# A graph attention layer on eight cores: layer-norm centring on GpSimd, the inverse root as a power, a shorter filler, later branches

### Which function is being tuned?

```python
h = jnp.maximum(_layernorm(x, axis=-1), 0.0)      # x: 8192 x 256, f32
h2 = h @ W                                        # W: 256 x 256
s1, s2 = h2 @ attn[:256, 0], h2 @ attn[256:, 0]
e = leaky_relu(s1[:, None] + s2[None, :], negative_slope=0.2)
e = where(adj > 0, e, -9e15)                      # adj: 8192 x 8192, int32
out = x + elu(softmax(e, axis=1) @ h2)
```

### What does the change do?

- The means and variances of groups 1 to 7 are all taken by ScalarE; VectorE's bn_stats are left for six tiles of group 0.
- The centring with ReLU of groups 1 to 7 moves from ScalarE to GpSimd, one instruction per tile.
- The inverse root of all groups is one GpSimd instruction, (variance + eps) to the power -0.5, in place of the seed and the Newton steps on VectorE.
- The second row of filler goes from 22 to 14 matmuls.
- Each engine that branches at the end first waits until all outputs are stored; only SyncE did so before.

```diff
 HELD, HELD_BEFORE, HELD_BEFORE_FIRST = 5, 1, 3
 
-BY_ACT = (2, 5) + (4,) * (GROUPS - 2)
-ACT_OUTS = 4
-NORM_STEPS = 4 + 3 * NEWTON_STEPS
+BY_ACT = (2,) + (GROUP,) * (GROUPS - 1)
+ACT_OUTS = 6
+FIRST_NORM_STEPS, NORM_STEPS = 2, 1
 PACK_STEPS = 3
-WARM_FIRST, WARM_SECOND, WARM_THIRD = 12, 22, 8
+WARM_FIRST, WARM_SECOND, WARM_THIRD = 12, 14, 8
...
@@ -284,6 +282,8 @@
 
         def in_general(eng, flag, hinted, general):
 
+
+            eng.wait_ge(out_stored, 16 * OWN)
             name = f"general_{eng.engine.value}"
             eng.br_eq(flag, 0, on_true=name + "_end", on_false=name).branch_hint(hinted, "LikelyTaken")
             with nc.body(name, valid_engines=[eng.engine]):
@@ -307,11 +307,15 @@
...
-        ACT_MEASURED_IN = (((), (3,), (4,), (), (), (), (), ()),) \
-            + (((0,), (1,), (2,), (3,), (), (), (), ()),) * (GROUPS - 1)
-        MEASURED_IN = (((), (), (5,), (6, 7), (), (), (), ()),) \
-            + (((4,), (5,), (6,), (7,), (), (), (), ()),) * (GROUPS - 1)
+        ACT_MEASURED_IN = (((3,), (4,), (5,), (6, 7), (), (), (), ()),) \
+            + (((0, 1), (2, 3), (4, 5), (6, 7), (), (), (), ()),) * (GROUPS - 1)
         OWN_DOTTED_BEFORE, OWN_DOTTED_AT = (4, 5), (6, 7)
         SCORED_AT, PACK_AT = 1, 2
-        CENTRED_IN = ((), (), (), (0, 1), (2, 3), (4, 5), (6, 7), ())
         DOTTED_IN = ((), (), (), (), (0, 1), (2, 3), (4, 5), (6, 7))
...
                 if n - X_RING >= 1:
                     sync.wait_ge(centred_ready, (n - X_RING + 1) * GROUP)
+                    sync.wait_ge(act_squares_ready, act_measured(n - X_RING + 1))
                 sync.dma_start(x_ring[:, (n - 1) % X_RING, :, :], x_dram[n]).then_inc(x_loaded[(n - 1) % X_RING], 16)
...
                 sync.dma_start(out_dram[t], out_rows[:, t, :]).then_inc(out_stored, 16)
-            sync.wait_ge(out_stored, 16 * OWN)
...
             pool.memset(ident[:, :], 0.0).then_inc(const_ready, 1)
             pool.memset(ln_weight[:, :], math.log(WEIGHT_SCALE)).then_inc(const_ready, 1)
             pool.memset(ln_value[:, :], math.log(VALUE_SCALE)).then_inc(const_ready, 1)
-            pool.wait_ge(const_ready, 4)
+            pool.memset(neg_half[:, :], -0.5).then_inc(const_ready, 1)
+            pool.wait_ge(const_ready, 5)
             pool.affine_select(out=ident[:, :], in_=ident[:, :], compare_op=ALU.not_equal, fill=1.0, base=0,
                                pattern=[[-1, PART]], channel_multiplier=1).then_inc(const_ready, 1)
+            def centre(n, k):
+                j = n * GROUP + k
+                pool.wait_ge(act_mean_ready, act_measured(n) + k + 1)
+                if n >= 2:
+                    pool.wait_ge(value_ready, j - 2 * GROUP + 1)
+                pool.tensor_scalar(centred[:, n % 2, k, :], x_tile(j), neg_mean[:, j:j + 1], 0.0, ALU.add, ALU.max) \
+                    .then_inc(centred_ready, 1)
+
+            for n in range(GROUPS):
+                if n > 0:
+                    for k in range(GROUP):
+                        centre(n, k)
+                pool.wait_ge(chain_step, chain_before(n) + norm_steps(n))
+                pool.tensor_tensor(rstd[:, group_of(n)], var_eps[:, group_of(n)], neg_half[:, :], ALU.pow) \
+                    .then_inc(rstd_ready, 1)
...
-            def centre(n, k):
-
-                if k < BY_ACT[n]:
-                    act.wait_ge(act_mean_ready, act_measured(n) + k + 1)
-                elif n == 0:
+            def centre(k):
+
+                if k < BY_ACT[0]:
+                    act.wait_ge(act_mean_ready, k + 1)
+                else:
                     act.wait_ge(mean_ready, (k - BY_ACT[0]) // 2 + 1)
-                elif k == BY_ACT[n]:
-                    act.wait_ge(mean_ready, FIRST_STEPS + n)
-                if n >= 2 and k == 0:
-                    act.wait_ge(value_ready, (n - 1) * GROUP)
-                j = n * GROUP + k
-                nc.scalar.activation(centred[:, n % 2, k, :], x_tile(j), ACT.Relu, bias=neg_mean[:, j:j + 1]) \
+                nc.scalar.activation(centred[:, 0, k, :], x_tile(k), ACT.Relu, bias=neg_mean[:, k:k + 1]) \
                     .then_inc(centred_ready, 1)
...
-                        for i in CENTRED_IN[k]:
-                            centre(n, i)
                         if k == GROUP - 1:
...
-                elif i == 2:
-                    op = nc.vector.tensor_scalar(seed[:, g], var_eps[:, g].bitcast(I32), 1, None,
-                                                 ALU.logical_shift_right)
-                elif i == 3:
-                    op = nc.vector.tensor_scalar(rstd[:, g].bitcast(I32), seed[:, g], -1.0, RSQRT_SEED,
-                                                 ALU.mult, ALU.add)
-                elif i % 3 == 1:
-                    op = nc.vector.tensor_tensor(newton[:, g], rstd[:, g], rstd[:, g], ALU.mult)
-                elif i % 3 == 2:
-                    op = nc.vector.scalar_tensor_tensor(out=newton[:, g], in0=newton[:, g], scalar=-0.5,
-                                                        in1=var_eps[:, g], op0=ALU.mult, op1=ALU.mult)
-                else:
-                    op = nc.vector.scalar_tensor_tensor(out=rstd[:, g], in0=newton[:, g], scalar=1.5,
-                                                        in1=rstd[:, g], op0=ALU.add, op1=ALU.mult)
                 op.then_inc(chain_step, 1)
...
             def finish_s2(p):
                 dve.wait_ge(s2_dotted, PARTS[p][1])
-                dve.wait_ge(chain_step, chain_normed(p))
+                dve.wait_ge(rstd_ready, max(p, 1))
                 nc.vector.tensor_tensor(s2_all[:, tiles_of(p)], raw_s2[:, tiles_of(p)], rstd[:, tiles_of(p)],
                                         ALU.mult).then_inc(s2_ready, 1)
...
-            steps = iter(range(NORM_STEPS))
-            for _ in range(NORM_STEPS - GROUP):
-                norm_step(0, next(steps))
+            for i in range(FIRST_NORM_STEPS):
+                norm_step(0, i)
             for k in range(GROUP):
                 dot_s1(k)
-                norm_step(0, next(steps))
             dve.wait_ge(s1_dotted, GROUP)
-            dve.wait_ge(chain_step, NORM_STEPS)
+            dve.wait_ge(rstd_ready, 1)
             nc.vector.tensor_tensor(s1_own[:, :], raw_s1[:, :], rstd[:, 0:OWN], ALU.mult).then_inc(s1_ready, 1)
...
+                    normed = more and GROUP // 2 <= k < GROUP - 1
                     if more and k == GROUP // 2:
-                        means_of_group(n)
-                    normed = more and GROUP // 2 <= k < GROUP - 1
-                    if normed:
-                        norm_step(n, next(steps))
-                        if k == GROUP // 2:
-                            norm_step(n, next(steps))
+                        norm_step(n, 0)
                     if g == 0:
                         if k == SCORED_AT:
                             for i in OWN_DOTTED_AT:
@@ -766,16 +750,11 @@
                             finish_s2(1)
                         if k == PACK_AT:
                             pack(1)
-                    if more:
-                        for i in MEASURED_IN[g][k]:
-                            measure(n, i)
                     for i in VALUES_IN[k]:
                         value_rest(g, i)
                     if normed:
-                        norm_step(n, next(steps))
                         for i in DOTTED_IN[k]:
                             dot_s2(n, i)
-                            norm_step(n, next(steps))
                     if more and k == GROUP - 1:
```

More of the change, by code:

```diff
@@ L46 @@
 LN_EPS = 1e-5
-RSQRT_SEED = float(0x5F3759DF)
-NEWTON_STEPS = 3
 MASKED = 9e15
@@ L100, in build_program @@
         ones = sb("ones", [PART, PART], FP32)
+        neg_half = sb("neg_half", [PART, GROUP], FP32)
         ln_weight = sb("ln_weight", [PART, 1], FP32)
@@ L114, in build_program @@
         var_eps = sb("var_eps", [PART, TILES], FP32)
-        seed = sb("seed", [PART, TILES], I32)
-        newton = sb("newton", [PART, TILES], FP32)
         rstd = sb("rstd", [PART, TILES], FP32)
@@ L210, in build_program @@
         chain_step = sem("chain_step")
+        rstd_ready = sem("rstd_ready")
         mean_ready = sem("mean_ready")
@@ L308, in chain_before, with norm_steps @@
         def chain_before(n):
-            return n * NORM_STEPS + (n + 1 if n else 0) * PACK_STEPS
+            return (FIRST_NORM_STEPS + (n - 1) * NORM_STEPS + (n + 1) * PACK_STEPS) if n else 0
+        def norm_steps(n):
+            return NORM_STEPS if n else FIRST_NORM_STEPS
         def chain_normed(p):
-            return p * PACK_STEPS + max(p, 1) * NORM_STEPS
+            return p * PACK_STEPS + FIRST_NORM_STEPS + max(p - 1, 0) * NORM_STEPS
         FIRST_STEPS = (GROUP - BY_ACT[0]) // 2
@@ L473, in _ @@
             for k in range(GROUP):
-                centre(0, k)
+                centre(k)
                 if k == 5:
@@ L482, in _ @@
                 squares_by_act(1, k)
-            act.wait_ge(const_ready, 5)
+            act.wait_ge(const_ready, 6)
```

(10 more changed lines are left out.)

### What does the profiler show before the change?

How to read it: one execution, slowest core, us unless ns; L and a number is a source line. 1 busy time by engine, 2 the same in 40 slices (tenths; PEclk the granted TensorE clock), 3 DMA queues, 4 the chain that set the end, 5 groups by cost and what they waited for, 6 DMA issues and landing times.

```text
span 208.1 us, 4689 instructions; the slowest of 8 cores (205.9 to 208.1 us)
## 1 busy us (share of the span) xinstructions
PE 196.3 (94%) x1686; PEld 172.1 (83%) x1686; DVE 168.9 (81%) x562; ACT 157.5 (76%) x364; POOL 0.9 (0%) x9
## 2 busy tenths in 40 slices
PE   8099999999999999999999999999999999999990
PEld 8089988788888888888888888888888888888870
DVE  0478989999999999999999999999999663034451
ACT  2578899999989989998999899899989200044441
POOL 1000000000000000000000000000000000000000
PEclk9759999999999999999999999999999999999998
DMA  5999999999989977998798689675520000001111
GB/s 48 326 308 336 313 321 334 316 326 334 323 257 255 348 233 246 291 298 305 227 326 298 216 288 340 213 296 198 202 87 3 0 0 3 0 13 41 55 50 57
DMA packets 7658, 43.86 MB, mean 211 GB/s; under 512 B 848, under 2 KB 1872, under 8 KB 2640
## 3 DMA queue, kind: packets, MB, share of 16 engines
q1 hardware_dynamic: 7632, 43.52, 64.5%
HBM read 42.47 MB, written 1.05 MB: 209 GB/s over the span
## 4 chain that ended last, share of the span: by engine, by line
PE 77%; DMA 10%; ACT 6%; SPq 2%; DVE 1%; issue 1%; DVEq 0%
PE acc L949 24%; PE acc L946 24%; PE acc L947 24%; DMA arena<-adj_columns 10%; PE acc L981 4%; ACT arena L407 3%; ACT arena L439 1%; PE acc L972 1%; ACT arena L456 1%; SPq L348 1%; SPq L345 1%; DVE arena L691 1%; ACT act_out L419 0%; ACT act_out L425 0%; DVE dot_out L631 0%
## 5 line engine op out<-in xcount | busy, mean ns | idle before, releaser
L949 PE MATMUL acc<-arena 128*128 128x257 f16 x512 | 139.5, 275 | 0.0
L946 PE MATMUL acc<-arena 128*128 128x257 f16 x512 | 138.7, 272 | 0.6 <-DVE arena L691 0.6
L947 PE MATMUL acc<-arena 128*128 128x257 f16 x512 | 139.0, 272 | 0.0
L691 DVE SCALAR_TENSOR_TENSOR arena<-r_bc,u_word,arena 128x1024 f32<-128x1024 f32 (+1 forms) x65 | 82.1, 1263 | 5.0 <-PE acc L949 4.3
L407 ACT ACTIVATE arena<-arena 128x1024 bf16<-128x1024 int32 x64 | 66.6, 1042 | 1.1 <-DMA arena<-adj_columns 1.1
L946 PEld LDWEIGHTS acc<-arena 128*128 128x128 f16 x512 | 50.4, 98 | 7.6 <-DVE arena L691 1.4
L947 PEld LDWEIGHTS acc<-arena 128*128 128x128 f16 x512 | 49.6, 97 | 8.2
L949 PEld LDWEIGHTS acc<-arena 128*128 128x128 f16 x512 | 49.7, 97 | 6.5
L456 ACT ACTIVATE arena<-arena,value_scale 128x256 f16<-128x256 f32 x64 | 30.2, 494 | 0.0
L631 DVE SCALAR_TENSOR_TENSOR dot_out<-arena,wa_bc 128x256 bf16<-128x256 f32 x72 | 29.2, 416 | 1.1 <-ACT wa_bc L461 1.1
L679 DVE SCALAR_TENSOR_TENSOR arena<-arena,value_scale 128x256 f16<-128x256 f32 x64 | 29.6, 474 | 0.0
(11 more groups left out here) (64 smaller groups left out, 99.2 us busy)
## 6 DMA issues: line engine op xcount, KB each, us to landing
arena<-adj_columns SPq DMA_DIRECT2D x32, 1024.0 KB, 7.8
arena<-x_nodes SPq DMA_DIRECT2D x7, 1024.0 KB, 10.2
x_own<-x_nodes SPq DMA_DIRECT2D x4, 256.0 KB, 6.9
out_rows<-out_rows_sb SPq DMA_DIRECT2D x8, 128.0 KB, 1.8
score_sb<-w_columns_attn SPq DMA_DIRECT2D x1, 258.0 KB, 7.9
w_sb<-w_rows SPq DMA_DIRECT2D x1, 256.0 KB, 13.3
```

The costliest lines, as they stand in the source:

```text
L691: nc.vector.scalar_tensor_tensor(out=word[:, j % WORD_RING, rows], in0=r_bc[:, rows], scalar=u_word[:, j:j + 1], in1=mask[:, j % MASK_RING ...
L946: nc.tensor.matmul(sums, high, value_high, start=(j == 0), stop=False)
L947: last = nc.tensor.matmul(sums, rest, value_high, start=False, stop=False)
L949: last = nc.tensor.matmul(sums, high, value_rest, start=False, stop=(j == TILES - 1))
```

### How fast was the old version?

| | before |
|---|---|
| median of 3 runs (lowest to highest) | 209.05 us (209.03 to 209.22) |
| the profiled execution's own time, its span | 209.9 us, 208.1 us |
| busy: TensorE, VectorE, ScalarE, GpSimd | 196.3, 168.9, 157.5, 0.9 us |
| VectorE busy in 80 to 100 us | 19.93 of 20 us |
| ScalarE busy in 80 to 100 us | 19.05 of 20 us |
| main matmul, start to start | 0.11 us, 192 in a group: 21.3 us |
| TensorE waiting for VectorE's word | 0.33 us before 30.25; about 0.6 us before 41.7 |
| ScalarE: one mean, one square, one centring (128x256) | 0.40 us, 0.49 us, 0.49 us |
| GpSimd: select on 128x128 (L395) | 0.29 us |
| last output computed (VectorE), end of span | 204.55 us, 208.1 us |

### What happened to the run time?

New time over old: 1.0117, so slower.

The changed kernel takes 211.47 us (median of 4 runs, 211.20 to 212.07) against 209.13 us for the kernel before (4 runs, 209.03 to 209.22): a ratio of 1.0117, 95% interval 1.0099 to 1.0136. It is 2.3 us slower.

A forecast was written before the change was run, and what follows sets the result against it. TensorE was taken to bound the kernel, so only an earlier start, fewer stalls or a shorter end could help. 0.4 us at the first stall and about 0.5 at the second gave 208.2 us, range 206.9 to 209.9.

The forecast's parts named there:

- the branches behind the last store I put at nothing, give or take 0.2 us: End of the kernel: the engines' branches after the last store were to change the time by nothing, give or take 0.2 us.
- The start, 0.8 us earlier: TensorE's start: eight fewer fillers let the chain go by r_word, at about 21.2 instead of 22.08 us.
- The stalls at 30 and 41 us, 0.9 us gained: TensorE's two short stalls in the first group: 0.4 us gained at the first, about 0.5 at the second.
- no longer waits for ScalarE's last centrings: Stall at 41 us: VectorE sheds this wait and some 2 us of work; GpSimd's centrings may take back most.
- The strongest case for slower: Six groups: GpSimd's centring costs VectorE 0.9 us a tile, TensorE starves 2.4 us in some; about 214 us; slower 0.25.
- the 0.6 us that was scaled from GpSimd's 128x128 select: Later groups: eight GpSimd centrings at up to 0.6 us, double the select's 0.29, were still to fit.

### Why was the prediction wrong?

The forecast was 208.2 us (206.9 to 209.9), faster; measured were 211.47 us, slower by 2.3 us.

**Main cause.** VectorE's program became 156 recorded instructions shorter, and its last branch, which jumps over the general path, came to stand, by counting, at the end of a piece of instructions: the pieces are 8,192 bytes long, a new one begins at the recorded instruction 570, and the branch is 569. VectorE then waits 3.3 to 3.7 us for the first instruction behind the jump, where the three other engines wait 0.4 to 0.6 us. The late branch (each engine first waits for the last store) puts that gap behind the store, where nothing hides it: from the last output row to the end pass 5.3 to 5.9 us instead of 3.4 to 3.6. With 28 one-column memsets added to VectorE's idle start the changed kernel took 209.40 us (ratio to the kernel before 0.9990, against 1.0117 without them), and 100 of them put the same gap into the kernel before with late branches, which went from 208.47 to 211.67 us (0.9951 to 1.0110).

The Trainium skill, "Runtime: NRT & Kernel Launch", section "Instruction fetch mechanics", says that a taken branch whose target isn't in the page window "forces a DMA fetch of the target page before execution can continue". The trace agrees in part: VectorE stands still for 3.3 to 3.7 us, and pieces are fetched in that time. But those of the queue that serves VectorE start 1.0 to 1.4 us behind the branch and have landed by 1.7 us, while VectorE goes on only at 3.3 us or later, and the kernels without the gap fetch such pieces as well, when all engines have already gone on. So what VectorE waits for isn't settled. The same section gives blocks of 16 KiB; the fetches on VectorE's queue are 8,192 bytes here, one in 119 to 129 of its recorded instructions, and those on TensorE's 16,384, and here the measurement decides.

**The step that failed: "the branches behind the last store I put at nothing, give or take 0.2 us".** The time behind the last output row, which this term stands for, grew by 2.1 us in the median of the cores. By themselves late branches are worth 1.0 us of gain: with them alone the kernel before took 208.47 us against 209.48, as the last store lands 1.7 to 1.9 us after its issue and not 2.6 to 2.8. Together with the moved branch they are a loss: with the branches early again the changed kernel took 209.98 us. The prediction gave no reason for the nothing; what an engine does directly behind its branch, and where the branch stands, has no term in it.

**The start, 0.8 us earlier: right.** The first main matmul came 1.0 us earlier in the median of the cores, and the filler was what had held it: TensorE now stands 0.23 us ahead of the transposes, waiting for VectorE.

**The stalls at 30 and 41 us, 0.9 us gained: wrong.** This was the second miss: without the gap at the end (28 memsets in front) the changed kernel took 209.40 us, as long as the kernel before, and not the 208.2 of the forecast. The step was that VectorE "no longer waits for ScalarE's last centrings". True, but ScalarE now takes all means and squares in the first tiles of a group, and VectorE's variance step behind the fifth tile's weights waits for the last of them: 1.87 us in the first group, 15.5 us in all. In the first group there is no lead yet, so TensorE starves for 0.4 us around 28.5 us and for 1.3 us ahead of the sixth tile on all eight cores, and for 1.84 us up to 175 us in sum. Before, only two of the eight cores lost 1.0 us. The prediction read the two stalls off the slowest core and took them for all. A start 1.0 us earlier and a loss of 1.84 us fit the last output row, 0.7 us later in the median of the cores. With that one step moved a tile later in the kernel with 28 memsets in front, TensorE lost 0.9 to 1.1 us instead of 1.6 to 1.9, and the ratio went from 0.9990 to 0.9956 (208.39 us).

**GpSimd and VectorE: no blocking that costs time.** The strongest case for slower was that the centring on GpSimd takes 0.9 us of VectorE a tile, which would make VectorE's period 23.7 us a group. The centring took 1.58 us, far over the 0.6 us that was scaled from GpSimd's 128x128 select, and yet the period was 20.5 us. Between 60 and 140 us VectorE's weights took 1,301 ns instead of 1,279 and its value step 543 instead of 472. With eight of each in a group that is 8 x (22 + 71) ns = 0.74 us; 2.2 us of the period are the wait for ScalarE's squares and 0.8 us one for its values. The excess stands only in instructions with a centring beside them: 1,314 ns against 1,277 for the weights, 564 against 473 for the value step. Mostly it is GpSimd that gets longer: on the slowest core the seven centrings with no two-input VectorE instruction beside them took 1.13 to 1.14 us, and the 19 that had one beside them all the time took 1.33 to 2.54 us, 1.95 on average. The Trainium skill, "SBUF — State Buffer", section "Who interferes with whom", says that a VectorE instruction with two SBUF inputs contends with a GpSimd instruction that reads SBUF, and calls the shared pair of ports an exclusive lock. The trace agrees that the two lengthen each other. If each centring held up VectorE for its whole 1.58 us, an estimate from that rule and the trace's duration, VectorE would lose 12.7 us a group; it loses 0.74 us. So a span on GpSimd is no measure of what VectorE loses, since it holds GpSimd's own waiting.

**The sum, in shares of the time before:** late branches alone -0.5%; the rest of the change, with the 28 memsets that take the gap away, +0.4% (0.9990 against 0.9951); the place +1.3% (1.0117 against 0.9990); together +1.2%. The three are differences along one chain of kernels, so they add up to the measured loss by themselves.

What stays open: why the place matters. A prefetch hint stands 56 instructions ahead of VectorE's branch. In the kernels with the small gap a piece of VectorE's instructions is fetched between the hint and the branch; in those with the large gap it isn't. Such a fetch is no general need: ScalarE in the kernel before has its hint at 384 and its branch at 429, its pieces come at 314 and would come next at about 441, and it went on after 0.5 us. Only two places were tried on VectorE, 57 and 85 instructions behind a multiple of 128. Moving only the jump's target by 28 places left the gap (212.31 us); hint and branch were not moved apart. That the fetches behind the early branches delay the last store was only argued: it fits that two of the store's 16 completions come late in those kernels alone.

### What carries over to other kernels?

If an edit that only removes work makes a kernel slower by some microseconds behind its last output, look at the first instruction behind each engine's last jump, engine by engine: a few instructions more or less in idle time, ahead of the hint and the branch, moved 3 us here. Measure such a kernel at two or three lengths of the program before judging the edit itself. And when statistics move to another engine, find the instruction of the first engine that waits for the last of them, and try it later: here an instruction of 0.17 us stood 1.87 us in its wait, and everything behind it on that engine with it.

### What was not expected of the hardware?

- A branch that by counting is the last instruction of an 8,192-byte piece: 2.8 to 4.0 us to the next instruction on VectorE over four kernels with eight cores each, against 0.4 to 0.6 us elsewhere.
- The last store of 128 KB landed about 1 us sooner for SyncE when no engine had branched ahead of it (1.4 against 2.4 us of waiting on the slowest cores): two of its 16 completions no longer come late.
- GpSimd's power on 8 columns took 1.69 us, longer than its centring of 256 columns with VectorE out of the way (1.13 us). Beside two-input VectorE instructions the same centring took up to 2.54 us.
- With the filler cut from 22 to 14 matmuls TensorE stood idle for 0.23 us, and its granted clock was 1.00 from 20 to 206 us, as before.
